# Attention in a fused layer: the normaliser by column sums broadcast over partitions, and the products with v ahead of the older pair's transpositions and projection

**Trace summary.** How to read it: one execution, slowest core, us unless ns; L and a number is a source line. 1 busy time by engine, 2 the same in 40 slices (tenths; PEclk the granted TensorE clock), 3 DMA queues, 4 the chain that set the end, 5 groups by cost and what they waited for, 6 DMA issues and landing times.

```text
span 312.5 us, 5530 instructions
## 1 busy us (share of the span) xinstructions
PE 275.5 (88%) x1785; PEld 252.4 (81%) x1786; DVE 163.1 (52%) x385; ACT 129.3 (41%) x241; POOL 81.1 (26%) x98
## 2 busy tenths in 40 slices
PE   2869899999988977899799999889999999999940
PEld 2768789898877866799699876689999999999820
DVE  0047785666767446953646298344333333443236
ACT  2124465579363106345524491034444444444300
POOL 9603000370002000004702788203222222322210
PEclk9979999999999779999979999999999999999995
DMA  6986219959614545920000312512222222220057
GB/s 184 203 202 221 53 37 340 395 220 318 144 37 64 194 72 98 287 72 0 2 0 15 109 68 86 76 45 73 80 71 66 62 67 62 67 74 14 0 168 276
DMA packets 46263, 36.09 MB, mean 115 GB/s; under 512 B 24707, under 2 KB 41828, under 8 KB 46229
## 3 DMA queue, kind: packets, MB, share of 16 engines
q1 hardware_dynamic: 41900, 24.45, 28.5%
q0 software_dynamic: 3280, 8.78, 8.7%
q10 hardware_dynamic: 1064, 2.62, 2.7%
HBM read 25.02 MB, written 12.42 MB: 120 GB/s over the span
## 4 chain that ended last, share of the span: by engine, by line
PE 59%; DMA 10%; DVE 9%; SPq 7%; POOL 7%; issue 5%; ACT 2%; POOLq 0%; DVEq 0%; ACTq 0%
PE ps L1573 15%; PE ps L1591 9%; PE ps L1485 8%; POOL slot_dram L597 7%; PE ps L1321 7%; SPq L438 4%; PE ps L1330 4%; PE ps L1581 3%; DMA wnat<-in_L_attn_p_w_dram 3%; DMA mix_dram<-ogr 2%; PE ps L1423 2%; PE ps L1286 2%; DVE hb L1207 2%; PE ps L1537 2%; DMA xs<-mix_dram 1%
## 5 line engine op out<-in xcount | busy, mean ns | idle before, releaser
L605 POOL DMA_INDIRECT y_dram<-sl_y,idx x25 | 24.6, 985 | 76.3 <-ACT sl_y L797 76.3
L1573 PE MATMUL ps<-w12h,sl_xTh 128*128 x100 | 34.3, 343 | 0.4 <-DVE sl_xTl L1148 0.4
L1181 DVE TENSOR_TENSOR sl_hTl<-ps,sl_hTh 128x384 fp32r<-128x384 f32 x25 | 14.0, 558 | 37.8 <-ACT sl_hTh L791 37.8
L1573 PE MATMUL ps<-w12l,sl_xTh 128*128 x100 | 32.2, 322 | 0.0
L1573 PE MATMUL ps<-w12h,sl_xTl 128*128 x100 | 32.1, 321 | 0.0
L797 ACT ACTIVATE sl_y<-ps,gate 128x256 f32<-128x256 f32 x25 | 11.8, 474 | 42.1 <-PE ps L1591 42.1
L597 POOL DMA_INDIRECT slot_dram<-xn,posu x18 | 22.4, 1245 | 20.6 <-DVE posu L1136 15.5
L1485 PE MATMUL ps<-x2Th,ws12h 128*128 128x384 f32 (+1 forms) x72 | 25.0, 347 | 2.5 <-DVE hsT L1052 2.3
L1556 PE MATMUL ps<-ws,hsT 128*128 128x256 f32 (+3 forms) x108 | 26.9, 394 | 0.0
L1556 PEld LDWEIGHTS ps<-ws,hsT 128*128 128x128 f32 (+3 forms) x108 | 18.8, 187 | 7.3 <-issue 5.3
L1485 PE MATMUL ps<-x2Th,ws12l 128*128 128x384 f32 (+1 forms) x72 | 24.4, 338 | 0.0
(11 more groups left out here) (235 smaller groups left out, 696.8 us busy)
## 6 DMA issues: line engine op xcount, KB each, us to landing
w<-in_L_ffn_W_dram SPq DMA_DIRECT2D x16, 352.0 KB, 8.2
slot_dram<-empty POOLq DMA_DIRECT2D x1, 3250.0 KB, 13.0
sl_x<-slot_dram SPq DMA_DIRECT2D x25, 128.0 KB, 2.1
w<-in_L_ffn_W_dram SPq DMA_DIRECT2D x8, 256.0 KB, 4.1
ws<-in_L_ffn_Ws_dram SPq DMA_DIRECT2D x2, 704.0 KB, 5.1
hb<-h_dram SPq DMA_DIRECT2D x1, 1024.0 KB
mix_dram<-og SPq DMA_DIRECT2D x8, 128.0 KB
xs<-mix_dram SPq DMA_DIRECT2D x8, 128.0 KB, 2.0
```

The lines of the kernel that those rows point to most:

```text
L605: pool.indirect_dma_start(out=y_dram, out_offset=bass.IndirectOffsetOnAxis(ap=idx[:, s:s + 1], axis=0), in_=sl_y[:, s % 2, :], in_offset=N ...
L1181: dve.tensor_tensor(sl_hTl[:, j, :], ps[:, 4 * j + 2, 0:KH * P], sl_hTh[:, j, :], ALU.subtract).then_inc(sl_hl, 1)
L1573: ins = pe.matmul(ps[:, 4 * j + n, 0:H], x[:, j, k * P:(k + 1) * P], w[:, at12], start=(k == 0 and w is w12hf and x is sl_xTh), stop=(k == ...
```

**Old kernel.**

| what | value |
| --- | --- |
| median of three runs | 311.56 us (311.17 to 316.54) |
| the profiled execution, its own time | 314.29 us |
| its span | 312.5 us |
| TensorE matmul busy | 275.5 us (88%) |
| VectorE busy | 163.1 us (52%) |
| ScalarE busy | 129.3 us (41%) |
| mean granted TensorE clock | 0.965 |

**Computes.**

```python
q = heads(softplus(gelu(x @ q_w1.T + q_b1) @ q_w2.T + q_b2))
k = heads(softplus(gelu(x @ k_w1.T + k_b1) @ k_w2.T + k_b2))
v = heads(gelu(x @ v_w.T + v_b)); g = heads(gelu(x @ g_w.T + g_b))
z = einsum('bhcn,bhc->bhn', q, k.sum(axis=-1)) * SCALE
z = 1.0 / (z + dim)                       # dim = 256, SCALE = 1/4
A = einsum('bhcn,bhcm->bhnm', q, k)
out = (einsum('bhnm,bhdm->bhdn', A, v) * SCALE + v) * z[:, :, None, :]
return (out.reshape(b, n, dim) * g.reshape(b, n, dim)) @ p_w.T + p_b
```

**Change tried.** The inverses are no longer made on 128x1 sums and then broadcast. TensorE first writes, for each image, the identity (divided by the scale) into the place of the products and the constant 255 into the place of the sums; both are then added to in PSUM. The column sums come from one matmul with a matrix of ones, so that they stand in all partitions, and VectorE inverts 128x256 of them and multiplies. `mixed` and `gate_mix` move ahead of `mix_turn`, `project` and `stream`, and only one `layer2` and one `soft_in` (before: two) stand ahead of the normaliser. The declarations of semaphores are left out of the diff.

```diff
@@ -160,10 +160,8 @@
 
         l0 = at[0]
         wTl1 = nc.alloc_sbuf_tensor_at("wTl1", [P, 4, KC, C], F32R, offset=l0)
-        mm2 = place("mm2", [P, 2, C])
-        zs = place("zs", [P, 2, KC])
-        zr = place("zr", [P, 2, KC])
         mm3 = place("mm3", [P, 2, C])
+        zr = place("zr", [P, 2, C])
         og = place("og", [P, 2, C])
         ogr = place("ogr", [P, C])
         at[0] = max(at[0], l0 + 4 * KC * C * 4, g0 + E * KC * 2 * H * 4)
@@ -193,6 +191,7 @@
 
         xs = place("xs", [P, XS, C], where=[w0, w0 + 4 * KC * C * 4])
         qkb = place("qkb", [P, 2 * C])
+        many = nc.alloc_sbuf_tensor_at("many", [P, P], F32, offset=at[0])
         posb = place("posb", [P, C])
         tokb = place("tokb", [P, C])
 
@@ -523,7 +522,7 @@
             pool.wait_ge(k_set, 6)
             pool.affine_select(out=ident[:, :], in_=ident[:, :], compare_op=ALU.not_equal, fill=1.0, base=0,
                                pattern=[[-1, P]], channel_multiplier=1).then_inc(k_ready, 1)
-            pool.affine_select(out=ident2[:, :, :], in_=ident2[:, :, :], compare_op=ALU.not_equal, fill=1.0, base=0,
+            pool.affine_select(out=ident2[:, :, :], in_=ident2[:, :, :], compare_op=ALU.not_equal, fill=1.0 / SCALE, base=0,
                                pattern=[[0, KC], [-1, P]], channel_multiplier=1).then_inc(k_ready, 1)
 
             pool.affine_select(out=before[:, :], in_=before[:, :], compare_op=ALU.is_gt, fill=0.0, base=0,
@@ -890,6 +889,8 @@
             weight_low(QW2)
             weight_low(KW2)
             xn_low(2)
+            dve.wait_ge(hi_r, TI)
+            dve.memset(many[:, :], SCALE * (C - 1)).then_inc(at_c, 1)
             dve.wait_ge(w_t, 7)
             for x in (xTl, k1Tl, q1Tl):
                 dve.memset(gaps(x).bitcast(F32), 0.0).then_inc(pads, 1)
@@ -925,27 +926,18 @@
                 j = b % 2
                 dve.wait_ge(at_a, b + 1)
                 if b >= 2:
-                    dve.wait_ge(at_z, b - 1)
-                dve.tensor_tensor(mm2[:, j, :], ps[:, j, 0:C], blocks[:, :, :].rearrange("p k c -> p (k c)"), ALU.mult).then_inc(at_m, 1)
-                dve.wait_ge(at_m, b + 1)
-                dve.tensor_tensor(mm2[:, j, :], mm2[:, j, :], ident2[:, :, :].rearrange("p k c -> p (k c)"), ALU.add).then_inc(at_m2, 1)
-
-            def inverses(gp):
-
-                for j in range(2):
-                    dve.wait_ge(at_z, 2 * gp + j + 1)
-                    dve.tensor_scalar(zs[:, j, :], ps[:, j, C:C + KC], float(C - 1), None, ALU.add).then_inc(at_zs, 1)
-                dve.wait_ge(at_zs, 2 * gp + 2)
-                if gp:
-                    dve.wait_ge(at_zb, 2 * gp)
-                dve.reciprocal(zr[:, :, :], zs[:, :, :]).then_inc(at_r, 1)
+                    dve.wait_ge(at_o, 2 * (b // 2))
+                dve.tensor_tensor(mm3[:, j, :], ps[:, j, 0:C], blocks[:, :, :].rearrange("p k c -> p (k c)"), ALU.mult).then_inc(at_m, 1)
+
+            def inverse(b):
+                j = b % 2
+                dve.wait_ge(at_z, b + 1)
+                dve.reciprocal(zr[:, j, :], ps[:, j, C:2 * C]).then_inc(at_r, 1)
 
             def scaled(b):
                 j = b % 2
-                dve.wait_ge(at_zb, b + 1)
-                if b >= 2:
-                    dve.wait_ge(at_o, 2 * (b // 2))
-                dve.tensor_tensor(mm3[:, j, :], ps[:, j, C:2 * C], mm2[:, j, :], ALU.mult).then_inc(at_m3, 1)
+                dve.wait_ge(at_r, b + 1)
+                dve.tensor_tensor(mm3[:, j, :], mm3[:, j, :], zr[:, j, :], ALU.mult).then_inc(at_m3, 1)
 
             def gate_mix(gp):
                 for j in range(2):
@@ -1002,20 +994,21 @@
                 nxt = SOFT_OF[gp + 1] if gp + 1 < TI else ()
                 masked(2 * gp)
                 masked(2 * gp + 1)
-                for v in nxt[0:2]:
+                for v in nxt[0:1]:
                     soft_in(v)
-                inverses(gp)
-                for v in nxt[2:]:
+                inverse(2 * gp)
+                scaled(2 * gp)
+                inverse(2 * gp + 1)
+                scaled(2 * gp + 1)
+                for v in nxt[1:]:
                     soft_in(v)
                 for v in nxt[0:1]:
                     soft_out(v)
-                scaled(2 * gp)
-                scaled(2 * gp + 1)
+                gate_mix(gp)
                 for v in nxt[1:]:
                     soft_out(v)
                 if nxt and gp >= 1:
                     stream(gp - 1)
-                gate_mix(gp)
             stream(TI - 2)
 
 
@@ -1340,14 +1333,19 @@
 
             def gram(gp):
 
-                pe.wait_ge(sp_q, SOFT_OF[gp][-1] + 1)
                 if gp:
                     pe.wait_ge(at_m3, 2 * gp)
+                diag = ident2[:, :, :].rearrange("p k c -> p (k c)")
+                pe.wait_ge(at_c, 1)
+                for b in (2 * gp, 2 * gp + 1):
+                    pe.matmul(ps[:, b % 2, 0:C], ident[:, :], diag, start=True, stop=False, skip_group_check=True)
+                    pe.matmul(ps[:, b % 2, C:2 * C], many[:, :], diag, start=False, stop=False, skip_group_check=True)
+                pe.wait_ge(sp_q, SOFT_OF[gp][-1] + 1)
                 for b in (2 * gp, 2 * gp + 1):
                     for m in range(KC):
                         qc, kc = slice(m * P, (m + 1) * P), slice(C + m * P, C + (m + 1) * P)
                         pe.matmul(ps[:, b % 2, qc], qk[:, b % QUADS, kc], qk[:, b % QUADS, qc],
-                                  start=(m == 0), stop=False, skip_group_check=True)
+                                  start=False, stop=False, skip_group_check=True)
                 for m in range(KC):
                     qc, kc = slice(m * P, (m + 1) * P), slice(C + m * P, C + (m + 1) * P)
                     for b in (2 * gp, 2 * gp + 1):
@@ -1360,19 +1358,9 @@
 
             def sums(b):
 
-                pe.wait_ge(at_m2, b + 1)
-                for m in range(KC):
-                    ins = pe.matmul(ps[:, b % 2, C + m:C + m + 1], mm2[:, b % 2, m * P:(m + 1) * P], ones[:, 0:1],
-                                    start=True, stop=True)
-                ins.then_inc(at_z, 1)
-
-            def spread(b):
-
-                pe.wait_ge(at_r, b // 2 + 1)
-                for m in range(KC):
-                    ins = pe.matmul(ps[:, b % 2, C + m * P:C + (m + 1) * P], zr[:, b % 2, m:m + 1].broadcast_to([P, P]),
-                                    ident[:, :], start=True, stop=True)
-                ins.then_inc(at_zb, 1)
+                pe.wait_ge(at_m, b + 1)
+                pe.matmul(ps[:, b % 2, C:2 * C], ones[:, :], mm3[:, b % 2, :], start=False, stop=True,
+                          skip_group_check=True).then_inc(at_z, 1)
 
             def mixed(gp):
                 if gp == 0:
@@ -1455,19 +1443,16 @@
             for gp in range(TI):
                 nxt = SOFT_OF[gp + 1] if gp + 1 < TI else ()
                 gram(gp)
-                for v in nxt[0:2]:
+                for v in nxt[0:1]:
                     layer2(v)
                 sums(2 * gp)
                 sums(2 * gp + 1)
-                for v in nxt[2:]:
+                for v in nxt[1:]:
                     layer2(v)
+                mixed(gp)
                 if gp >= 1 and nxt:
                     mix_turn(gp - 1)
-                spread(2 * gp)
-                spread(2 * gp + 1)
-                if gp >= 1 and nxt:
                     project(gp - 1)
-                mixed(gp)
 
 
             def shared_up(v):
```

More of the change, by code:

```diff
@@ L278, in fused_layer @@
         sp, sp_y, sp_a, sp_e, sp_l, sp_q = (sem(n) for n in ("sp", "sp_y", "sp_a", "sp_e", "sp_l", "sp_q"))
-        at_a, at_m, at_m2, at_z, at_zs, at_r, at_zb, at_m3, at_o, at_g = (
-            sem(n) for n in ("at_a", "at_m", "at_m2", "at_z", "at_zs", "at_r", "at_zb", "at_m3", "at_o", "at_g"))
+        at_c, at_a, at_m, at_z, at_r, at_m3, at_o, at_g = (
+            sem(n) for n in ("at_c", "at_a", "at_m", "at_z", "at_r", "at_m3", "at_o", "at_g"))
         hb_r, xs_t, xs_c, y_p, h2_r, st2, mv2, sd2, rs2_r, n2, n2_t, n2_c, n2_l, r_l, lg_r, lg_z = (
```

**After the run.** Slower: a run takes 4.5% more time than it did.

The kernel became slower. Its median is 328.64 us, that of the kernel before 314.05 us in the same comparison; the ratio is 1.0448, 95% interval 1.0328 to 1.0569. The ratio leaves out executions more than 1.5% above the fastest of their kernel, the profiled one of the kernel after among them, so it is not the quotient of the two medians.

What follows compares the result with a forecast made beforehand. The prediction took the ring of TensorE, VectorE and ScalarE around each pair of images as the bound. Starting matmuls +2.0 and pairs +3.0, +2.5, +1.5, -0.2 gave +8.8 us on 311.56: 320 us, range 313 to 325.

Steps and rivals of the forecast that it cites:

- A wide reciprocal costs by the column: VectorE, two reciprocals of 256 columns per pair: 5 to 8 ns per further column, say 1.9 us each, 3.8 us per pair.
- The rival, that it costs no more than other operations of its size: VectorE: a wide reciprocal takes 0.43 us, time about 311 us; no chance of its own, within 2% got 0.31.
- The starting matmuls lie on the path: TensorE, behind the projection and ahead of the products: four matmuls of 256 columns, 1.95 us, +2.0 before the first pair.
- What is removed from TensorE: Per pair, the transposed small sums and the broadcast of the inverses go: eight records in 1.06 us.
- The sum, +3.0, +2.5, +1.5 and -0.2 us for the four pairs: Ring of pairs: reciprocals and starting matmuls less broadcast and additions; with +2.0 before the first pair, together +8.8 us.
- The starting point, 311.56 us: Time of the kernel before, to which the prediction added its +8.8 us.
- That the order of the work matters beyond the reciprocals' length: VectorE: reciprocals run ahead of the second half of the additions feeding ScalarE, whose three 0.64 us steps start later.

**Why the prediction was right in its cause and wrong in its size.**

The kernel took 1.0448 times the time of before (328.64 us; 320 with an upper end of 325 were predicted). The main cause is the reciprocal on VectorE: for every pair of images two inversions of 128x256 broadcast sums, 1.75 us each, stand in place of one of 128x4 in 0.18 us, on the path between the products of q and k and the products with v. With nothing but these reciprocals replaced by multiplications of the same size (0.42 us) the changed kernel took 312.39 us, 0.9958 of the kernel before; with nothing but such reciprocals added to the kernel before, that one took 326.60 us, 1.0365.

- *A wide reciprocal costs by the column, 1.5 to 2.2 us.* Right: 1.75 us. The estimate came from three small ones, 177, 192 and 216 ns for 3, 6 and 9 columns. From 4 columns (178 ns) to 256 (1749 ns) it is 6.2 ns per column. The Trainium skill, page "VectorE: DVE Perf Modes", section "First, the fixed hardware budget", says that the reciprocal is an iterated division with a repeat count of 8; with the 0.96 GHz that its "Specifications" give, that would be, as an estimate and if each repeat took one cycle per column, 2.13 us for 256 columns. The measured 1.75 us is less, and decides.
- *The rival, that it costs no more than other operations of its size.* Fell on the same number. What it would have brought was right: with 0.42 us for the step the time was 312.39 us, for which about 311 had been given. Part of what the third and last pair won back there is the clock, though: it was 1.00, where the kernel before was granted 0.92 and 0.87.
- *The starting matmuls lie on the path and cost 2.0 us ahead of the first pair.* Right for that place (1.73 us). For the later pairs they mattered little by themselves: without all sixteen the kernel still took 322.41 us, 1.0303, since the products then waited 2.13 us for the softplus that the reciprocals had put off.
- *What is removed from TensorE, put at 1.06 us for the small sums and the broadcast together.* That row is the broadcast alone. The small sums took a further 0.95 us, and the broadcast sums that replace them take 1.03 us, so the term stands.
- *The sum, +3.0, +2.5, +1.5 and -0.2 us for the four pairs.* This is the step that failed. Every term had been taken at TensorE's full clock, and what new waits cost by the clock was put at nothing. Measured were +3.8, +1.8, +2.9 and +0.6 us, and a further +2.3 us up to the shared expert, where the sum had nothing. Behind waits of 0.70 and 1.35 us within the products with v, and of 1.97 and 0.87 us in the last pair, the granted clock was 0.87, 0.80 and 0.73, and what followed ran at half speed: a projection of 3.78 in place of 1.99 us, starting matmuls of 0.86 in place of 0.43 us. With these waits filled by idle matmuls the clock was granted in full and the four pairs took +2.6, +1.9, +0.7 and -0.3 us; the kernel took 321.30 us, 1.0242. So of the 4.5 points of loss about 2 are the lowered clock (1.0448 less 1.0242; with intervals of 1.2 and 0.7 points to either side this share is rough, but in the traces too the shared expert begins about 6 us earlier, at 139.60 in place of 145.65 us). The rest is the waits and the added work themselves. The Trainium skill, page "TensorE: Matmul & The Clock Gate", section "What's actually happening", says that the throttled state is the default and that activity releases it. The trace agrees: 0.73 to 0.87 with the waits empty, 1.00 with them filled.
- *That the sum is so near at the full clock, 6.8 us for the four pairs against 4.9 measured, is in part luck.* The kernel before ran its third and fourth pair partly at the lower clock (0.92 and 0.87 granted from 90 to 122 us, a projection of 2.84 in place of 1.95 us), for which the prediction had no term either. This makes the +0.7 and -0.3 us smaller than the price of the waits and the added work.
- *The starting point, 311.56 us.* In the comparison the kernel before had a median of 314.05 us; that is 2.5 of the 8.6 us by which 320 was missed. As a ratio 1.027 was predicted and 1.0448 measured.
- *That the order of the work matters beyond the reciprocals' length.* Not settled. In the order of before, the changed normaliser took 324.19 us, 1.0298 (1.0222 to 1.0374), which overlaps the change as it stands. Without reciprocals and starting matmuls the new order with broadcast sums took 312.83 us, 0.9924 (0.9868 to 0.9980).

**What to carry to other kernels.**

Ask of an operation that is to be done on a broadcast tile whether its time goes by the column, and read that from the sizes already in the trace: spreading 4 columns for a pair of images to 256 for each image before the inversion saved TensorE the broadcast of the inverses (1.06 us per pair) and gave VectorE 3.5 us of reciprocals per pair. A new wait on the engine with a variable clock can be charged twice, once for itself and once for the work behind it at the lower clock, so a sum at full speed is easily too low; look also whether the kernel before already pays this. Where such a wait can't be removed, idle matmuls in it can give the second part back (here 1.0242 in place of 1.0448).

**What the runs showed of the hardware that was not expected.**

Two short waits close together were followed by the lower clock of TensorE: 0.70 and 1.35 us with 0.7 us of matmuls between them, and matmuls behind them took twice their time, in the first pair and in the third. With the waits filled the clock stayed at 1.00, so the waits had a part in it. They do not settle it alone: the second pair had waits of 0.85 and 1.36 us, and its projection still ran at the full clock (1.99 us); and with only the starting matmuls left out, the third pair had the same 0.70 and 1.35 us, and its projection also took 1.99 us. What decides stays open.

A reciprocal on VectorE took 178 ns for 4 columns and 1749 ns for 256, where a multiplication of the same 256 columns took 418 ns.
